# Three orderings in a fused patch, attention and MLP kernel: first loads, GpSimd's slot, and VectorE's last slots

**Profile.** How to read it: one execution, slowest core, us unless ns; L and a number is a source line. 1 busy time by engine, 2 the same in 40 slices (tenths; PEclk the granted TensorE clock), 3 DMA queues, 4 the chain that set the end, 5 groups by cost and what they waited for, 6 DMA issues and landing times.

```text
span 430.6 us, 9577 instructions
## 1 busy us (share of the span) xinstructions
PE 416.5 (97%) x3526; PEld 346.8 (81%) x3526; DVE 295.4 (69%) x864; ACT 249.7 (58%) x498; POOL 172.7 (40%) x258
## 2 busy tenths in 40 slices
PE   6999899999999999899999999999999999999996
PEld 5989899999999999656669587697777766667786
DVE  0577698988898887746886356576488777666553
ACT  1143545555566645589863747737466787666662
POOL 2356533365666556710346043142235433444100
PEclk9999999999999999999998899999999999999999
DMA  7998998776899675766686040330421233332111
GB/s 223 241 251 211 208 226 193 166 185 175 193 192 210 167 180 125 134 185 133 157 115 166 2 128 2 75 75 0 75 61 41 48 75 75 88 75 65 44 32 59
DMA packets 80145, 54.40 MB, mean 126 GB/s; under 512 B 64355, under 2 KB 70348, under 8 KB 80003
## 3 DMA queue, kind: packets, MB, share of 16 engines
q1 hardware_dynamic: 80099, 53.80, 53.7%
HBM read 30.66 MB, written 7.94 MB: 90 GB/s over the span
## 4 chain that ended last, share of the span: by engine, by line
PE 74%; DVE 7%; POOL 6%; ACT 4%; DMA 4%; issue 3%; SPq 1%; DVEq 0%; ACTq 0%; POOLq 0%
PE bank L546 11%; PE bank L770 8%; PE bank L772 8%; PE bank L771 8%; PE bank L746 5%; PE bank L747 5%; PE bank L748 5%; PE bank L749 5%; PE bank L750 5%; PE bank L828 2%; DMA xt<-v 2%; DVE x L1250 2%; PE bank L604 2%; PE bank L811 2%; PE bank L809 2%
## 5 line engine op out<-in xcount | busy, mean ns | idle before, releaser
L1404 DVE SCALAR_TENSOR_TENSOR glo<-g,up,ghi 128x512 f16<-128x512 f32 (+2 forms) x108 | 82.2, 767 | 67.5 <-ACT ghi L960 67.4
L951 ACT ACTIVATE g<-bank,b_sb,down 128x512 f32<-128x512 f32 (+2 forms) x108 | 81.0, 753 | 45.7 <-PE bank L750 45.6
L770 PE MATMUL bank<-w2hi,ghi 128*128 128x192 f16 (+2 forms) x414 | 101.9, 246 | 0.0
L771 PE MATMUL bank<-w2lo,ghi 128*128 128x192 f16 (+2 forms) x414 | 101.8, 246 | 0.0
L772 PE MATMUL bank<-w2hi,glo 128*128 128x192 f16 (+2 forms) x414 | 101.8, 246 | 0.0
L960 ACT ACTIVATE ghi<-g,up 128x512 f16<-128x512 f32 (+2 forms) x108 | 75.0, 699 | 0.0
L546 PE MATMUL bank<-wtok_sb,xa_sb 128*128 128x192 f32 x384 | 69.2, 330 | 2.6 <-DMA xa_sb<-in_xa 2.6
L546 PEld LDWEIGHTS bank<-wtok_sb,xa_sb 128*128 128x128 f32 x384 | 61.8, 190 | 2.9 <-DMA xa_sb<-in_xa 2.9
L1098 POOL TENSOR_TENSOR v<-x,v 128x512 f16<-128x512 f32 (+2 forms) x18 | 20.6, 1142 | 93.5 <-ACT v L923 93.4
L1083 POOL TENSOR_TENSOR v<-x,v 128x384 f16<-128x384 f32 x32 | 28.4, 889 | 65.4 <-ACT v L896 65.4
L896 ACT CAST v<-x 128x384 f16<-128x384 f32 x32 | 16.4, 512 | 58.3 <-DVE x L1250 58.3
(11 more groups left out here) (188 smaller groups left out, 857.1 us busy)
## 6 DMA issues: line engine op xcount, KB each, us to landing
xa_sb<-in_xa SPq DMA_DIRECT2D x32, 384.0 KB, 3.6
xb_sb<-in_xb SPq DMA_DIRECT2D x16, 384.0 KB, 5.0
out_ab<-h SPq DMA_DIRECT2D x15, 384.0 KB
aout_sb<-in_aout SPq DMA_DIRECT2D x5, 576.0 KB, 4.7
h<-in_txtb SPq DMA_DIRECT2D x16, 90.0 KB, 4.1
xt<-v SPq DMA_TRANSPOSE x82, 3.4
ain_sb<-in_ain SPq DMA_DIRECT2D x2, 576.0 KB, 5.4
ain_sb<-in_ain SPq DMA_DIRECT2D x3, 288.0 KB, 3.1
```

What stands on the lines that cost most here:

```text
L770: eng.matmul(out, hi, w2hi[:, q, :], start=(q == 0), stop=False)
L771: eng.matmul(out, hi, w2lo[:, q, :], start=False, stop=False)
L951: eng.activation(g32[:, u % 4, 0:N], ps_f1[u % 4][:, 0:N], ACT.Gelu, bias=b1_sb[:, q:q + 1], scale=down[:, 0:1]).then_inc(gelu_done, 1)
L1404: eng.scalar_tensor_tensor(glo[:, s % 2, q, 0:N], g32[:, u % 4, 0:N], up[:, 3:4], ghi[:, s % 2, q, 0:N], ALU.mult, ALU.subtract).then_inc( ...
```

**Timings so far.**

| what | value |
|---|---|
| time, median of 3 runs | 431.82 us (427.4 to 432.02) |
| time of the profiled execution | 432.43 us |
| span of the profiled execution | 430.6 us |
| mean granted clock of TensorE | 0.992 |
| TensorE busy | 416.5 us, 97% of the span |
| VectorE busy | 295.4 us, 69% |
| ScalarE busy | 249.7 us, 58% |
| GpSimd busy | 172.7 us, 40% |
| TensorE's share of the chain of work that ended last | 74% |
| shares of VectorE, GpSimd, ScalarE and DMA in that chain | 7%, 6%, 4%, 4% |

**Reference program.**

```python
h = patches(x) @ W.T + b
h = concatenate([h, txt], axis=1)
n = layernorm(h)
h = h + softmax(causal(n @ n.T / sqrt(192))) @ n
n = layernorm(h)
patch_out = gelu(n[:, 6:] @ fc1_w.T + fc1_b) @ fc2_w.T + fc2_b
cls_out = chosen_route(n[:, :6])
h = h + concatenate([cls_out, patch_out], axis=1)
```

**Modification.** Three edits. In the loads at the start, the first tile of patches (`xa`) goes ahead of the bias, and the second one (`xb`) ahead of the first text columns. In GpSimd's slot, `scales(i + 4)` goes ahead of the slot's extra work. In VectorE's slots from 26 on, `normalise(i + 3)` goes ahead of `low_probs(i)`; it has rows to normalise up to slot 28.

```diff
             eng.dma_start(xl_sb[:, part, :], xl[:, part, :]).then_inc(ld_first[k], 16)
+        eng.dma_start(xa_sb[:, 0], xa[0]).then_inc(ld_xa[0], 16)
         eng.dma_start(btok_sb[:, :], btok).then_inc(ld_btok, 16)
-        eng.dma_start(xa_sb[:, 0], xa[0]).then_inc(ld_xa[0], 16)
+        eng.dma_start(xb_sb[:, 0], xb[0]).then_inc(ld_xb[0], 16)
         eng.dma_start(hc[:, C_FIRST, :], txtc[:, C_FIRST, :]).then_inc(ld_hc[0], 16)
-        eng.dma_start(xb_sb[:, 0], xb[0]).then_inc(ld_xb[0], 16)
...
             if i == 0:
                 scale_c(1)
+            scales(i + 4)
             if i in mid_slot:
                 mid_slot[i]()
-            scales(i + 4)
...
-                low_probs(i)
-                normalise(i + 3)
+                if i < NB - 6:
+                    low_probs(i)
+                    normalise(i + 3)
+                else:
+                    normalise(i + 3)
+                    low_probs(i)
                 first_tile(i + 4)
```

**After the run.** Change in run time: +0.67%.

The changed kernel took 432.62 us (median of 18 runs, 430.45 to 435.41), the kernel before 429.78 us in the same session (18 runs). The ratio is 1.0067, with a 95% interval of 1.0039 to 1.0094: 2.84 us slower, where 2.8 us faster was forecast.

The account below looks back on a forecast made before the run. TensorE was taken to bound most of the span, with gains at the edges where it waits: 0.4 + 0.6 + 1.8 = 2.8 us off 431.8, so 429.0 us, range 426.8 to 431.6.

Parts of the forecast that it names:

- earlier scales there buy nothing: Slots from 50 to 160 us: TensorE has no idle time, so earlier scales gain nothing; no time counted.
- The first term: Start of kernel: first patch load issued one issue (0.43 us) earlier; TensorE needs those patches to begin; 0.4 us off.
- a way to a slower kernel: Start and last slots: late text columns block VectorE, costing 1.5 us; later low probabilities cancel the last slots' gain; 433.3 us.
- The second term: Slot 1: masks go behind the power, normalisation starts 0.61 us earlier; about 0.6 us off TensorE's 1.55 us exponents wait.
- The third term: Last slots: transposes 1.2 to 1.4 us earlier; TensorE's first wait goes, 0.8 us off the second; together 1.8 us.

**Why the prediction was wrong.**

The main cause of the loss is an order on GpSimd that the forecast passed over. The forecast said that from 50 to 160 us TensorE has no idle time and that earlier scales there buy nothing, so it counted nothing for this stretch. That step failed: earlier scales bought nothing, but the work that moved behind them was not free. In the slots of images 15, 19 and 23 that work is GpSimd's power (the reciprocal root of the variance) for the MLP's first rows, and VectorE normalises those rows in the same slot. VectorE's idle time ahead of that normalisation rose from 1.2 us to 2.4 us each time, 3.5 us in all. The low half of the probabilities, next in VectorE's order, came that much later, and TensorE could hide only a small part of it: its waits for the low half were 1.34, 1.29 and 0.65 us, where before only the first was there, with 0.48 us. The stretch from the exponents of image 16 to those of image 26 grew from 54.76 us to 57.99. Putting that power alone behind, in the kernel before, cost 0.70% (0.33% to 1.06%) and 2.86 us in that stretch; putting it alone back ahead, in the changed kernel, brought the stretch to 54.84 us. This is shown from both sides. The 0.48 us also say that the forecast misread the trace before: TensorE did idle in that stretch, at 113.82 us, for this very low half. That TensorE is busy in a stretch says that little can be gained there by feeding it sooner; it does not say that feeding it later costs nothing.

The first term, 0.4 us for the patch load issued one place earlier, is not to be seen. The first patch product did start at 8.64 us instead of 10.09. But VectorE's addition to the leftover tokens needs the bias that lost its place: it ran at 9.16 us, released by the bias load, where before it ran at 7.54 us behind TensorE. The queue waits for it before it issues the patch tiles 2 and 3, at 11.43 and 11.89 us where it was 9.81 and 10.28. TensorE also stood 2.51 us for a patch tile at 23.58 us, and the exponents of image 0 started at 26.85 us against 26.75 before. The bias did not hold this tile up: it was issued at 15.23 us, before the change at 16.10, and landed 8.3 us later. With the old order of loads, in the kernel before with only the MLP's power moved, TensorE's first patch product started at 9.19 us, and it stood 1.71 us for the same tile. In four profiles with the new order of loads the exponents of image 0 started between 25.97 and 27.98 us, in two with the old one at 26.75 and 26.41: no gain is to be seen, and so few profiles of a start that spreads by 2 us can't show a small gain or loss. The timeline after, with the releasers at the start:

```profile
9.16 0.36 DVE L1167 TENSOR_TENSOR left_sb<-bank,btok_sb 128x192 f32<-128x192 f32 x1 [9.16 <-DMA btok_sb<-in_btok]
10.93 0.36 DVE L1172 BATCH_NORM_STATS2 stc<-hc 119x6 f32<-119x192 f32 x1 [1.42 <-DMA hc<-in_txtc]
...
11.43 0.43 SPq L395 DMA_DIRECT2D xa_sb<-in_xa  x1
11.89 0.43 SPq L396 DMA_DIRECT2D xa_sb<-in_xa  x1
```

The forecast also named a way to a slower kernel, 433.3 us: text columns that land later, for 1.5 us, and later low halves of the probabilities that cost the last slots their gain. The first part did not come: VectorE read the text columns at 10.93 us, before at 11.00. The second did, as told below. That 433.3 us lies near the measured 432.62 is luck, as it counted nothing for the three stalls. The forecast also counted from 431.82 us, the median of three runs; the median of 18 is 429.78.

The second term, 0.6 us in slot 1, where GpSimd built masks ahead of the power, was right. The masks went behind the power, the normalisation started at once (38.62 us instead of 39.29, with no idle ahead of it), and the way from image 0's exponents to image 3's took 16.25 us instead of 17.02. It took 16.25 to 16.26 us in all three kernels with the scales ahead of the masks, and 17.00 in both others with the masks ahead.

The third term, 1.8 us in the last slots, was 0.33 us, for two reasons. First, it was summed wrongly. The forecast added the first of TensorE's two waits for transposed rows to a part of the second, but the second wait ends when the last transposed rows land, so ahead of that point TensorE cannot gain more than these transposes gain, which the forecast itself put at 1.2 to 1.4 us. Taking away the first wait makes TensorE arrive sooner and wait longer at the second. Second, the last transposes were issued only 0.10 us earlier, counted from the exponents of image 26. Once the power stands ahead of the extra work, its end releases both VectorE's normalisation and GpSimd's extra work, and the two met. In the chain of waits after, one of the pairs of normalisations reads

```profile
168.90 0.09 DVE x L1250
169.00 0.82 issue
169.82 0.37 DVE x L1250
```

and GpSimd's bias addition ran from 168.78 to 169.78: the second normalisation started 0.04 us behind its end. The pairs took 1.29, 1.79 and 1.28 us. The low half of the probabilities now stands behind them, and TensorE's waits for weighted sums in these slots grew from 0.27 us to 1.43 (0.78, 0.38 and 0.27), which ate nearly all of what its waits for transposed rows lost, from 2.19 us to 0.94. With the GpSimd work of these slots put behind the attention the pairs took 0.67 us, the last transposes were issued 1.25 us earlier, and images 26 to 31 took 18.91 us: 1.07 us less than before the change, near the size that the transposes allowed. The Trainium skill, in "SBUF — State Buffer", section "Who interferes with whom", says that VectorE's `tensor_scalar` can enter a mode that takes a pair of ports shared with GpSimd, that whichever engine issues first holds the pair for its whole instruction, and that the other is blocked, not slowed. The trace agrees as far as it goes: GpSimd's addition started 0.12 us ahead of the first normalisation of the pair, and that one took 1.00 us, where it takes 0.37 us alone, and ended 0.12 us behind the addition. The kernel before had this too, on its MLP rows: beside a GpSimd instruction from 159.52 to 160.65 us, its pair took 1.32 us.

Between images 3 and 16 the changed kernel lost 0.40 us more, 0.31 of it in one TensorE wait for VectorE at 74.00 us. VectorE was late there by a wait for a text load:

```profile
72.89 0.36 DVE L1230 BATCH_NORM_STATS2 st<-h 128x6 f32<-128x192 f32 x1 [0.99 <-DMA h<-in_txtb]
```

The load was issued at 67.07 us, 0.75 us earlier than before the change, where VectorE did not wait for it. The kernel with only the four-tile power put back, alike up to there, waited 0.40 us for it and lost nothing on TensorE. Why the load landed late is open.

**What to carry to other kernels.**

Before work is put behind something in an engine's order, look up who waits for that work, and in which slot: an operation that stands idle for 1.2 us already, in the same slot, has no room. A stretch in which the bounding engine hardly idles is one in which a delay passes through nearly whole: of 3.5 us here, 2.8 us became waits of TensorE. Where two waits of one engine follow each other, the later event bounds the gain of both, and the two are not added.

**What the runs showed of the hardware that was not expected.**

VectorE's normalisation of 128x192 elements in float32 did not run beside GpSimd's additions and subtractions of 128x256 elements and more: pairs of 0.67 us took 1.28 to 1.97 us, and the one held at the time ended 0.11 to 0.12 us behind GpSimd's instruction. GpSimd's additions and powers on 128x2 elements did not hold it: beside them, from 116.42 us on after the change, a pair took 0.64 us. In the timeline this is no wait with a releaser, but a longer operation; only the chain of waits cut it in two, with "issue" between.
